# Norm chains, first rows and fills of the first attention stage rearranged; TensorE's expert slots in one loop

## The diff under test

One of the two sets of key buffers, `kz_hi`, is cleared by ScalarE and no longer by GpSimd. In the first stage the second norm's chain of every sample runs on VectorE, and only the first norm's chain of samples 1 to 3 stays on GpSimd; the second norm's statistics are taken tile by tile in the residual. The rows of sample 1 are transposed after the first two scores of sample 0, ScalarE and VectorE take the first query rows earlier, the sigmoid's table is asked for early, and the choice and the ranks of a sample's rows are made one step earlier. The blocks end without GpSimd's drain. In the experts' stage the loads of `W2` and `W3` of the first expert come after the first gathered slot, and TensorE's slots of an expert are one loop with the waits for weights in each slot.

```diff
@@ -155,6 +155,7 @@
         br = sb("br", [P, E0])
         prob = sb("prob", [P, PAIRS, S])
 
+        warm = sb("warm", [P, 1])
         r_top, r_posf = sb("r_top", [P, TB]), sb("r_posf", [P, TB])
         r_eq, r_place = sb("r_eq", [P, TB, E0]), sb("r_place", [P, TB, E0])
         r_oh, r_sum = sb("r_oh", [P, TB, E0], BF16), sb("r_sum", [P, E0])
@@ -164,7 +165,7 @@
         wh_ok, wl_ok, kp_done, kT_ok, odd_ok, kzh_ok, kzl_ok = (
             sem(n) for n in ("wh_ok", "wl_ok", "kp_done", "kT_ok", "odd_ok", "kzh_ok", "kzl_ok"))
         vp_done, vz_ok, vz0, kz0 = sem("vp_done"), sem("vz_ok"), sem("vz0"), sem("kz0")
-        wk_ld, n0_ok = sem("wk_ld"), sem("n0_ok")
+        wk_ld, n0_ok, rp_ok = sem("wk_ld"), sem("n0_ok"), sem("rp_ok")
         bn_ok, mv_ok, rs_ok, ln_step = sem("bn_ok"), sem("mv_ok"), sem("rs_ok"), sem("ln_step")
         n1_ok, t1_done, th1_ok, tl1_ok = (sem(n) for n in ("n1_ok", "t1_done", "th1_ok", "tl1_ok"))
         n2_ok, t2_done, th2_ok = sem("n2_ok"), sem("t2_done"), sem("th2_ok")
@@ -175,11 +176,11 @@
         i_ok, mk_ok, tg_ok, g_ld, z_ok, z_st = (sem(n) for n in ("i_ok", "mk_ok", "tg_ok", "g_ld", "z_ok", "z_st"))
         WK, WV, WQ, WO = range(4)
         KZ = C * B * QUADS * 2 * KEYS
-        KZ_FILLS = 2 * KZ // FILL
+        KZ_FILLS = KZ // FILL + 1
         Z0 = 16 * -(-k["xs0"].shape[0] // 1024)
         ps = k["ps"]
 
-        block = ctx.enter_context(nc.Block())
+        block = ctx.enter_context(nc.Block(no_gpsimd_drain=True))
 
         @block.sync
         def _(sp):
@@ -224,10 +225,9 @@
                                     base=HD - 1, pattern=[[HD, HPC]], channel_multiplier=-1).then_inc(mk_ok, 1)
             nc.gpsimd.affine_select(out=k["below"][:], in_=k["below"][:], compare_op=ALU.is_gt, fill=0.0,
                                     base=0, pattern=[[1, P]], channel_multiplier=-1).then_inc(mk_ok, 1)
-            for t in (kz_hi, kz_lo):
-                flat = f32(t[:].rearrange("p c b r a n -> p (c b r a n)"))
-                for a in range(0, KZ, FILL):
-                    nc.gpsimd.memset(flat[:, a:a + FILL], 0.0).then_inc(kz0, 1)
+            flat = f32(kz_lo[:].rearrange("p c b r a n -> p (c b r a n)"))
+            for a in range(0, KZ, FILL):
+                nc.gpsimd.memset(flat[:, a:a + FILL], 0.0).then_inc(kz0, 1)
 
             def normalised(q, b, out, done, tiles=range(TB)):
                 for i in tiles:
@@ -235,12 +235,6 @@
                                                    ALU.mult, ALU.add)
                 last.then_inc(done, 1)
 
-            pool.wait_ge(rs_ok, 1)
-            normalised(0, 0, xq, n0_ok, range(HALF, TB))
-            nc.gpsimd.memset(vz[:], 0.0).then_inc(vz0, 1)
-            nc.gpsimd.memset(k["ones_b"][:], 1.0).then_inc(mk_ok, 1)
-            for a in range(0, k["zeros"].shape[1], FILL):
-                nc.gpsimd.memset(k["zeros"][:, a:a + FILL], 0.0).then_inc(z_ok, 1)
             for e in range(E0):
                 nc.gpsimd.memset(k["r_rank"][:, e:e + 1], float(E0 - e)).then_inc(r_ld, 1)
             nc.gpsimd.memset(k["r_seen"], 0.0).then_inc(r_ld, 1)
@@ -249,6 +243,12 @@
             for e in range(E0):
                 nc.gpsimd.memset(k["r_base"][0:1, e:e + 1], float(e * T)).then_inc(r_ld, 1)
 
+            pool.wait_ge(rs_ok, 1)
+            normalised(0, 0, xq, n0_ok, range(HALF, TB))
+            nc.gpsimd.memset(vz[:], 0.0).then_inc(vz0, 1)
+            nc.gpsimd.memset(k["ones_b"][:], 1.0).then_inc(mk_ok, 1)
+            for a in range(0, k["zeros"].shape[1], FILL):
+                nc.gpsimd.memset(k["zeros"][:, a:a + FILL], 0.0).then_inc(z_ok, 1)
             def scatter(b):
                 pool.wait_ge(n2_ok, b + 1)
                 pool.wait_ge(z0_st, Z0)
@@ -259,20 +259,21 @@
 
             steps = 0
             for q in range(1, LAST):
-                pool.wait_ge(mv_ok, q + 1)
-                last, steps = normalise(nc, pool, ln_mv[:, q], ln_half[:], ln_tmp[:],
-                                        ln_rstd[:, q], ln_shift[:, q], ln_step, steps)
-                last.then_inc(rs_ok, 1)
-                pool.wait_ge(rs_ok, q + 1)
                 b, kind = NORMS[q]
                 if kind == 0:
+                    pool.wait_ge(mv_ok, q + 1)
+                    last, steps = normalise(nc, pool, ln_mv[:, q], ln_half[:], ln_tmp[:],
+                                            ln_rstd[:, q], ln_shift[:, q], ln_step, steps)
+                    last.then_inc(rp_ok, 1)
+                    pool.wait_ge(rp_ok, b)
                     pool.wait_ge(t1_done, b)
                     normalised(q, b, xq, n1_ok)
                 else:
+                    pool.wait_ge(rs_ok, b + 2)
                     normalised(q, b, k["xn"][:, b * TB:(b + 1) * TB, :], n2_ok)
                     if b:
                         scatter(b - 1)
-            pool.wait_ge(rs_ok, LAST + 1)
+            pool.wait_ge(rs_ok, B + 1)
             normalised(LAST, B - 1, k["xn"][:, (B - 1) * TB:, :], n2_ok, range(HALF, TB))
             scatter(B - 2)
 
@@ -302,6 +303,9 @@
                 act.wait_ge(pv_done, C * b + c + 1)
                 nc.scalar.activation(oT_hi[:, c], ps[:, 6 + c, :], ACT.Copy).then_inc(oh_ok, 1)
 
+            act.wait_ge(i_ok, 5)
+            flat = kz_hi[:].rearrange("p c b r a n -> p (c b r a n)").rearrange("p (a n) -> p a n", n=P)
+            nc.scalar.activation(flat, k["ident"][:, None, :].to_broadcast([P, KZ // P, P]), ACT.Copy, scale=0.0).then_inc(kz0, 1)
             act.wait_ge(k["ctx_ld"], 16)
             nc.scalar.activation(ctx_hi[:], ctx_raw[:, :, :, None, :].to_broadcast([P, C, B, 2, KEYS]), ACT.Copy).then_inc(ctxh_ok, 1)
             act.wait_ge(wk_ld, 16)
@@ -323,6 +327,9 @@
             input_hi(0)
             weights_hi(WV)
             weights_hi(WO)
+            act.wait_ge(g_ld, 16)
+            nc.scalar.activation(k["tg"][:], k["g_raw"][:], ACT.Tanh).then_inc(tg_ok, 1)
+            nc.scalar.activation(warm[:], k["ident"][:, 0:1], ACT.Sigmoid)
             act.wait_ge(kp_done, 1)
             nc.scalar.activation(kT[:].rearrange("p c b n -> p c (b n)"), ps[:, 4:6, 0:B * KEYS], ACT.Copy).then_inc(kT_ok, 1)
             act.wait_ge(odd_ok, 1)
@@ -337,24 +344,24 @@
 
             spread(0)
             spread(1)
+            q_hi(0)
             spread(2)
-            q_hi(0)
             spread(3)
-            input_hi(1)
-            act.wait_ge(g_ld, 16)
-            nc.scalar.activation(k["tg"][:], k["g_raw"][:], ACT.Tanh).then_inc(tg_ok, 1)
 
             for s in range(B + 1):
                 if s < B:
                     sigmoid(s, range(0, 2))
+                if s == 0:
+                    input_hi(1)
+                    sigmoid(0, range(2, 4))
                 if s + 1 < B:
                     q_hi(s + 1)
                 if s < B:
-                    sigmoid(s, range(2, 6))
+                    sigmoid(s, range(2 if s else 4, 6))
                     output_hi(s, 0)
                     sigmoid(s, range(6, PAIRS))
                 if s == B:
-                    act.wait_ge(rs_ok, LAST + 1)
+                    act.wait_ge(rs_ok, B + 1)
                     normalised(LAST, B - 1, k["xn"][:, (B - 1) * TB:, :], n2_ok)
                 if s >= 1:
                     act.wait_ge(t2_done, s)
@@ -370,10 +377,9 @@
         def _(dve):
             def statistics(b, kind):
                 q = NTH[b, kind]
-
-                for i in range(TB if q < LAST else 0):
-                    last = nc.vector.bn_stats(ln_st[:, i, :], k["x"][:, b * TB + i, :])
-                if q < LAST:
+                if kind == 0:
+                    for i in range(TB):
+                        last = nc.vector.bn_stats(ln_st[:, i, :], k["x"][:, b * TB + i, :])
                     last.then_inc(bn_ok, 1)
                 dve.wait_ge(bn_ok, 3 * q + 1)
                 for i in range(TB):
@@ -385,9 +391,9 @@
                 nc.vector.tensor_scalar(ln_rstd[:, q].bitcast(I32), ln_var[:].bitcast(I32), -0.5, float(RSQRT_SEED),
                                         ALU.mult, ALU.add).then_inc(mv_ok, 1)
                 dve.wait_ge(mv_ok, q + 1)
-                if q in (0, LAST):
+                if kind or not b:
                     normalise_on_vector(nc, dve, ln_mv[:, q], last_half[:], last_tmp[:], ln_rstd[:, q], ln_shift[:, q], last_step,
-                                        q // LAST).then_inc(rs_ok, 1)
+                                        b + kind).then_inc(rs_ok, 1)
 
             def norm_1(b):
                 dve.wait_ge(x_ld[b], 16)
@@ -414,13 +420,10 @@
                     dve.wait_ge(y_done, n + 1)
                     nc.vector.scalar_tensor_tensor(out=k["x"][:, n, :], in0=ps[:, 2 + n % 2, 0:D], scalar=k["tg"][:, 0:1],
                                                    in1=k["x"][:, n, :], op0=ALU.mult, op1=ALU.add).then_inc(y_used, 1)
-                    if b == B - 1:
-                        dve.wait_ge(y_used, n + 1)
```

(48 more changed lines are left out.)

## The program it belongs to

```python
x = x + tanh(g_xattn[0]) * sigmoid_attention(layernorm(x), ctx)   # 16 heads, 64 keys, out @ Wo.T
x = x + tanh(g_ffn[0])   * routed_ffn(layernorm(x))               # argmax of 8 experts
x = x + tanh(g_xattn[1]) * softmax_attention(layernorm(x), ctx, mask)
x = x + tanh(g_ffn[1])   * (routed_ffn_2(layernorm(x)) + shared_ffn(layernorm(x)))

def routed_ffn(h):        # h: 2048 x 256
    top = argmax(h @ Wr + br)
    for e in range(8):
        a = gelu(h @ W1[e] + b1[e])       # 1024 wide
        a = gelu(a @ W2[e] + b2[e])       # 512 wide
        out += (top == e) * (a @ W3[e] + b3[e])
```

## Baseline

| what | value |
|---|---|
| timed runs | 846.9, 850.42, 854.37 us |
| the profiled execution's own time | 845.6 us |
| its span in the profile | 843.9 us |
| mean granted TensorE clock | 0.914 |
| TensorE matmul busy | 668.2 us (79%) |
| VectorE busy | 522.7 us (62%) |
| ScalarE busy | 333.4 us (40%) |
| GpSimd busy | 223.0 us (26%) |

### Profiler output for the unedited kernel

One profiled execution on the slowest core, in us unless ns is written; L12 is line 12 of the kernel. 1 busy time (PEld: TensorE's weight loads), 2 busy tenths in 40 slices (PEclk: granted clock), 3 DMA queues, 4 the chain that ended last, 5 costly groups with the idle time before them and its releaser, 6 DMA issues. The chain is left out here.

```text
span 843.9 us, 15006 instructions
## 1 busy us (share of the span) xinstructions
PE 668.2 (79%) x4947; PEld 613.7 (73%) x4948; DVE 522.7 (62%) x1289; ACT 333.4 (40%) x553; POOL 223.0 (26%) x377
## 2 busy tenths in 40 slices
PE   2888840768999998999841666786989789999996
PEld 2556640768999988999831444574879779999996
DVE  7744344557744578444855898886564776545656
ACT  3643315435433455323552345435323334333431
POOL 7562533000000000000007075454000550110152
PEclk9999965789999999999985897987999899999998
DMA  6999117254510055910004001000000720111124
GB/s 206 418 419 400 71 45 257 94 158 154 163 68 25 25 155 158 383 62 25 19 14 149 7 0 51 0 1 1 1 1 1 268 88 26 51 35 39 50 76 137
DMA packets 22998, 90.72 MB, mean 108 GB/s; under 512 B 4401, under 2 KB 8754, under 8 KB 17362
## 3 DMA queue, kind: packets, MB, share of 16 engines
q1 hardware_dynamic: 15794, 68.64, 21.8%
q0 software_dynamic: 7168, 21.63, 8.6%
HBM read 50.94 MB, written 45.61 MB: 114 GB/s over the span
## 5 line engine op out<-in xcount | busy, mean ns | idle before, releaser
L1462 ACT ACTIVATE e_h<-psum,e_be 128x256 f32<-128x256 f32 x144 | 67.6, 474 | 149.2 <-PE psum L52 146.8
L50 PE MATMUL psum<-e_h_hi,e_w_hi 128*128 128x256 f32 x384 | 110.4, 288 | 6.2 <-DVE e_w_lo L1553 5.5
L51 PE MATMUL psum<-e_h_lo,e_w_hi 128*128 128x256 f32 x384 | 108.1, 281 | 0.0
L52 PE MATMUL psum<-e_h_hi,e_w_lo 128*128 128x256 f32 x384 | 108.0, 281 | 0.0
L1545 DVE CAST e_h_hi<-e_h 128x256 fp32r<-128x256 f32 x144 | 43.5, 302 | 89.7 <-ACT e_h L1462 89.7
L1861 ACT ACTIVATE vz<-psum,fb 128x256 f32<-128x256 f32 x112 | 52.6, 475 | 97.8 <-PE psum L52 97.7
L50 PEld LDWEIGHTS psum<-e_h_hi,e_w_hi 128*128 128x128 f32 x384 | 72.5, 189 | 9.7 <-DVE e_w_lo L1553 8.8
L51 PEld LDWEIGHTS psum<-e_h_lo,e_w_hi 128*128 128x128 f32 x384 | 72.5, 189 | 0.0
L52 PEld LDWEIGHTS psum<-e_h_hi,e_w_lo 128*128 128x128 f32 x384 | 72.5, 189 | 0.0
L50 PE MATMUL psum<-e_gT_hi,e_w_hi 128*128 128x256 f32 x192 | 56.5, 294 | 14.8 <-issue 7.0
L1547 DVE TENSOR_TENSOR e_h_lo<-e_h,e_h_hi 128x256 fp32r<-128x256 f32 x144 | 61.3, 426 | 4.9
(11 more groups left out here) (409 smaller groups left out, 2138.8 us busy)
## 6 DMA issues: line engine op xcount, KB each, us to landing
xs<-zeros SPq DMA_DIRECT2D x18, 1024.0 KB, 18.1
e_w_raw<-in_W SPq DMA_DIRECT2D x18, 1024.0 KB, 5.4
ys<-zeros SPq DMA_DIRECT2D x6, 1024.0 KB, 23.8
ys<-e_yo POOLq DMA_DIRECT2D x14, 256.0 KB, 6.0
e_xg<-xs POOLq DMA_DIRECT2D x13, 256.0 KB, 7.3
e_w_raw<-in_W SPq DMA_DIRECT2D x6, 512.0 KB, 8.1
f_w_lo<-fw SPq DMA_DIRECT2D x6, 512.0 KB, 6.2
ys<-x_norm POOLq DMA_DIRECT2D x10, 256.0 KB, 2.6
```

The source lines that it names most:

```text
L50: nc.tensor.matmul(out, wh, xh, start=start, stop=False)
L51: nc.tensor.matmul(out, wh, xl, start=False, stop=False)
L52: return nc.tensor.matmul(out, wl, xh, start=False, stop=stop)
L1462: nc.scalar.activation(h32[:, m % RING], ps[:, HIDDEN_BANKS[m % RING], 0:SLOT], ACT.Gelu, bias=be[:, m:m + 1]).then_inc(gelu_ok, 1)
```

## A guess before measuring

The prediction took TensorE as busy in mid-stage, with savings only from stalls at the edges: 4 (start) + 3 (seam) + 6 (gather) + 8 (expert loop) - 1 (VectorE) = 20 us, from 850.4 to 830 us, range 819 to 842.

## Timing with the edit

Change in run time: -3.3%.

The changed kernel takes 820.17 us, median of ten runs (818.29 to 823.64), against 848.77 us for the kernel before (845.71 to 854.37): a ratio of 0.9669 with a 95% interval of 0.9644 to 0.9694, or 28.6 us less. The profiled execution of the changed kernel took 820.6 us, its span is 819.2 us; that is 24.7 us less than the span before. Of the other 4 us, 3.2 are that the profiled execution of the kernel before took 845.6 us, less than its median; the two profiles cannot say where they lie.

A forecast was written before the change was run, and what follows sets the result against it.

The forecast's parts named there:

- Where to look: Whole kernel: TensorE is busy in the middle of the stages, so nearly all of the saving must come from stalls at the edges.
- The one loop for the slots: TensorE's expert loop: first entry into the slot's second copy costs a 7.03 us stall; one copy removes it, 8 us saved.
- The feared slower outcome: Expert loop: jumps back reload the long body's code, six at 7.03 us, 42 us against 12 gained, about 880 us; slower 0.04.
- The gather of the first slot: Start of the experts' stage: holding the larger loads until the first gather has landed shortens TensorE's wait, 6 us saved.
- The fills: Kernel start: GpSimd's fills hold the first norm; half on ScalarE moves the chain up about 3.7 us, 4 us in the sum.
- The first scores ahead of sample 1's rows: First stage: scores no longer wait for the second batch's rows, but the second query projection does; nothing added.
- The seam: First stage to experts: last scatter moves before the logits and the drain goes; the logits' end then bounds, 3 us saved.
- the microsecond that the prediction allowed for them: Ends of the later stages: their drains, now gone, may add a microsecond of saving, outside the sum.
- Giving back 1 us for VectorE: First stage: fused statistics (0.43 us a tile) and the vector chain load VectorE, 1 us lost.

## Looking back

### Why the prediction was right in its direction, and where its steps failed

The main cause of the gain is stall time taken from TensorE at five places before the third slot of the experts. In the two profiles these are 7.0 us between the first and the second expert, 5.9 us before the first gathered slot, 3.7 us at the seam between the first two stages, 3.3 us before the first transposes and 3.2 us between these and the first output projection. With 0.8 us in the middle of the first stage 24.0 us are gone by the third slot, and in the rest of the kernel 0.7 us more.

- **Where to look: right.** The prediction said that TensorE is busy in the middle of the stages and that the saving must come from edges. Matmul busy time stayed at 668 us, and the stretch from the third to the thirteenth slot took 217.0 us in both.
- **The one loop for the slots: size about right, mechanism wrong.** The prediction took the 7.03 us stall for the first entry into the second copy of the slot, and took 8 us off. The profiles show 7.0 us gained around it. But the first two experts have one slot each, so at that point the second copy had never been entered. With a copy added that is never run, the stall was 7.32 us and the kernel took 829.3 us; with two live copies 7.17 us and 829.06 us, against 820.17 us with one. What costs is the first move on to the next expert past a slot's code that is skipped: 7.3 us in that stretch, the rest of the 8.9 and 9.1 us lying in other stages, where the granted clock was lower. Of the stall 1.7 us are a wait for weights that stays; behind it the matmuls ran at the slow clock (0.41 us each against 0.28 us), which cost 1.8 us more. Between the same slots the kernel before has two packets on an instruction queue that the changed kernel lacks, and both kernels with a skipped copy have them again. The Trainium skill, page "Runtime: NRT & Kernel Launch", section "Instruction fetch mechanics", says that a taken branch whose target lies outside the window already loaded has to wait for a fetch by DMA; the trace agrees on this first pass, with 5.3 us over the wait. It does not bear out a price at every jump: in the kernel before the same jumps from the second expert to the third and from the fourth to the fifth, with one slot each, cost nothing (23.9 us from transposes to transposes in both kernels). Whether the jump forward or the jump back to the top right behind it waits, no run separates.
- **The feared slower outcome did not come.** The prediction gave it as a reload at every jump back to the top of the one long body, 7.03 us for each of six. There are thirteen slots over six experts, so seven such jumps, and from the third to the thirteenth slot the changed kernel took the time of the one before.
- **The gather of the first slot: right, 5.9 us for 6.** The prediction held the larger loads back until the slot had landed. With W2 and W3 not held back the kernel took 826.06 us, and TensorE's wait for the first gathered slot was 20.48 us in place of 14.73 us. Both parts of it moved: the wait for the last scatter (5.17 against 3.32 us before the issue) and the gather itself (7.0 against 3.1 us).
- **The fills: right, 3.3 us for the 3.7 forecast (4 in the sum).** The prediction had the first norm held by GpSimd's fills of the key buffers. With GpSimd filling both buffers again a 128x4 VectorE operation took 4.09 us against 0.32 us, and the first transposes started at 15.67 us against 11.96 us. The Trainium skill, page "SBUF — State Buffer", section "Who interferes with whom", says that a GpSimd operation and a VectorE operation of such a kind exclude each other: the first to issue holds the shared ports for its whole instruction. The trace agrees that they exclude each other, but the VectorE operation was held through a whole row of fills of 0.47 us each: in the kernel before it ended at 10.13 us, the eighth of them at 10.11 us.
- **The first scores ahead of sample 1's rows: the step that failed most.** The prediction said that the second query projection needs those rows anyway and added nothing. But in the kernel before TensorE stood idle for 3.8 us ahead of these transposes, for the last 2.4 us of it with scores ready, and those scores are work that is done either way. In the profiles 3.2 us were gained between the first transposes and the first output projection. With that order undone the second query projection came only 0.8 us later, as the prediction's premise has it, but the first output projection 2.7 us later; the other 0.5 us no run tells apart from the earlier handling of the first queries. How much of it reaches the end is open: the kernel took 822.25 us, with an interval that overlaps the changed kernel's 820.17 us, and the last transposes came 1.5 us later, within the 3.6 us by which traces of the same code differ there. A need that stays says when one matmul can start, not whether the time before it is used.
- **The seam: 3.7 us for 3, by an interaction.** The prediction credited the earlier last scatter and the missing drain of GpSimd together, at the change from the first stage to the second. Either is enough: with the drains back the stretch from the last transposes to the second stage stayed at 7.7 us, with the scatter late again it stayed at 7.7 us, with both it was 11.0 us (11.4 us in the kernel before). The three drains that follow cost nothing, so the microsecond that the prediction allowed for them was not there.
- **Giving back 1 us for VectorE: not shown either way.** The prediction charged 1 us for the fused statistics and the norm chain on VectorE. From the first output projection to the last transposes the profiles took 69.55 us before and 68.75 us after, but four traces of the changed code took 67.35 to 70.96 us, by how often the granted clock fell. What is shown is a gain that the prediction did not have: with the choice of the expert in its old, later place two waits of TensorE for it come back, 0.91 and 1.64 us. The kernel before has one such wait (0.95 us) and one of 1.65 us for GpSimd's normalised rows in that stretch, and the changed kernel neither. No run puts the norm chain or the statistics back alone, so what they cost is open.

The sum was 20 us; the profiles show 24.7 us, the medians 28.6 us. The measured 820.17 us is inside the range but 1.2 us from its lower end. Of the missing 4.7 us in the profiles 3.2 are the first scores, taken at nothing, and 1.8 the middle of the stage, where the clock decides as much as the code; that the 7.0 us of the one loop came near the 8 forecast is luck, as its reason was wrong. The last 1.3 us stand in the fourth stage (188.9 against 187.6 us), where traces of kernels with the changed kernel's own code took 186.7 to 188.7 us, so they need no cause in the change. Not settled is where the 4 us between profiles and medians lie.

### What to carry to other kernels

When an engine waits for an operand, ask what else is ready that it must do sometime, and put it there; that the waiting matmul cannot start sooner does not make the reordering worthless. A long piece of code that is skipped can cost on the first skip even if it never runs (7.3 us here), so fold a written-out first iteration into its loop when the waits it carries are harmless in later ones. And where two parts of a change each hide the same tail, undoing one shows nothing: undo both before either is called worthless. Before a difference of 1 or 2 us is given to a change, look at how far traces of the same code lie apart in that stretch.

### What the runs showed of the hardware that was not expected

- The first time TensorE passes a slot's body that is skipped costs 5.5 us beyond the wait that stays (7.17 and 7.32 us against 1.69 us), whether it is live code or dead, and 1.8 us of slow clock behind it; later passes cost nothing measurable.
- Without the drain of GpSimd the other engines pass a block's end while GpSimd is still in its last scatter: VectorE started the next stage at 118.72 us, the scatter ended at 119.45 us.
- Loads of 2.5 MB more beside a gather of 256 KB stretched the gather from 3.1 to 7.0 us.
- A 128x4 operation of VectorE that takes 0.17 to 0.32 us took 3.84 and 4.09 us beside a row of GpSimd fills of 0.47 us each: it was held for more than one of them.
- Four traces of the same code up to the last transposes of the first stage differ by 3.6 us there (107.00 to 110.58 us). The granted clock, the mean of parts at 2.4 and at 1.2 GHz, fell to 0.83 to 0.86 in one stretch of 10 us of the fastest and in three of the slowest.
